# Beginning two up products and one down product of an expert layer between the transposed scores of the next block

## What was changed

Only ORDER changes. U.0.0 moves ahead of the transposed scores A3.1.1, U.0.1 behind them, and D.0.0 behind A3.1.3; they stood behind A4.1, F0h.0 and U.0.1. The rest of the list is the same sequence with its lines broken at other places. Since every engine follows the list, ScalarE's Silu of U.0.0 and U.0.1 move with the matmuls.

The diff, without the lines that only break elsewhere:

```diff
-    Sl.0-1 Sl.6 Sl.4 A3.0.0 A0b.1 A3.0.1-2 V.0 Y.0 A3.0.3 A1.1.0-1 A4.0 A1.1.2-3 A4t.0 A1.1.4 Sl.8 A1.1.5 Sl.2
-    Sl.5 A5a.0 A5b.0 A2.1 A3.1.4 F0s.0 F0a.0 A3.1.0 F0b.0 A3.1.1 F0c.0 A3.1.2-3 F0g.0 A4.1 U.0.0 A4t.1 A5a.1
-    F0h.0 U.0.1 D.0.0 A5b.1 U.0.2 F0s.1 F0d.0 U.0.3 D.0.1-2 F0a.1 U.0.4 F0b.1 D.0.3 F0c.1 U.0.5-6 R.0.0-2 F0e.0
...
+    Sl.0-1 Sl.6 Sl.4 A3.0.0 A0b.1 A3.0.1-2 V.0 Y.0 A3.0.3 A1.1.0-1 A4.0 A1.1.2-3 A4t.0 A1.1.4 Sl.8 A1.1.5 Sl.2 Sl.5
+    A5a.0 A5b.0 A2.1 A3.1.4 F0s.0 F0a.0 A3.1.0 F0b.0 U.0.0 A3.1.1 U.0.1 F0c.0 A3.1.2-3 D.0.0 F0g.0 A4.1 A4t.1 A5a.1
+    F0h.0 A5b.1 U.0.2 F0s.1 F0d.0 U.0.3 D.0.1-2 F0a.1 U.0.4 F0b.1 D.0.3 F0c.1 U.0.5-6 R.0.0-2 F0e.0 F0g.1 R.0.3
...
```

More of the change, by code:

```diff
@@ L51 @@
     A0s.0 P.0 A0a.0 K.0 A0b.0 Sh.0 W0.0 A1.0.0-1 Sh.1 A1.0.2-3 Sh.2 A1.0.4-5 A2.0 A0s.1 A3.0.4 Sl.3 A0a.1 Sl.7
-    Sl.0-1 Sl.6 Sl.4 A3.0.0 A0b.1 A3.0.1-2 V.0 Y.0 A3.0.3 A1.1.0-1 A4.0 A1.1.2-3 A4t.0 A1.1.4 Sl.8 A1.1.5 Sl.2
-    Sl.5 A5a.0 A5b.0 A2.1 A3.1.4 F0s.0 F0a.0 A3.1.0 F0b.0 A3.1.1 F0c.0 A3.1.2-3 F0g.0 A4.1 U.0.0 A4t.1 A5a.1
-    F0h.0 U.0.1 D.0.0 A5b.1 U.0.2 F0s.1 F0d.0 U.0.3 D.0.1-2 F0a.1 U.0.4 F0b.1 D.0.3 F0c.1 U.0.5-6 R.0.0-2 F0e.0
[L55 to L60, removed]
+    Sl.0-1 Sl.6 Sl.4 A3.0.0 A0b.1 A3.0.1-2 V.0 Y.0 A3.0.3 A1.1.0-1 A4.0 A1.1.2-3 A4t.0 A1.1.4 Sl.8 A1.1.5 Sl.2 Sl.5
+    A5a.0 A5b.0 A2.1 A3.1.4 F0s.0 F0a.0 A3.1.0 F0b.0 U.0.0 A3.1.1 U.0.1 F0c.0 A3.1.2-3 D.0.0 F0g.0 A4.1 A4t.1 A5a.1
+    F0h.0 A5b.1 U.0.2 F0s.1 F0d.0 U.0.3 D.0.1-2 F0a.1 U.0.4 F0b.1 D.0.3 F0c.1 U.0.5-6 R.0.0-2 F0e.0 F0g.1 R.0.3
+    D.0.4-5 U.0.7 F0h.1 Rb.0 U.0.8 D.0.6 R.0.4-5 U.1.0 R.0.6 D.0.7-8 R.0.7-8 F2.0 G0s.0 U.1.1-2 F0d.1 D.1.0 U.1.3
+    G0a.0 L.0 D.1.1 G0c.0 U.1.4 D.1.2 T.0 U.1.5 G0d.0 R.1.0 U.1.6 R.1.1 D.1.3 T.1 U.1.7 R.1.2 F0e.1 D.1.4 U.1.8
+    D.1.5 R.1.3 O.0.0 D.1.6 Rb.1 R.1.4 G0b.0 Ot.0 R.1.5-6 D.1.7-8 R.1.7-8 F2.1 G0s.1 O.0.1 G1.0.0 G0a.1 G1.0.1
+    Pk.0.0 O.0.2 O.0.4 G0c.1 G1.0.2 O.0.3 G0d.1 G1.0.3 Pk.0.1 G1.0.4 Pk.0.2 N.0 Pk.0.3-4 G2a.0 O.1.0 G0b.1 Ot.1
+    G2b.0 G1.1.0 O.1.1 G2c.0 O.1.2 Pk.1.0 O.1.3 G1.1.1 G3a.0 Pk.1.1 G1.1.2 O.1.4 Pk.1.2 G3b.0 G1.1.3 G3s.0 G1.1.4
+    Pk.1.3 G3c.0 Pk.1.4 G2a.1 G3d.0 G2b.1 G2c.1 G3a.1 G3b.1 G3s.1 G3c.1 G3d.1
 """
```

## What the kernel has to compute

```python
# x: (4, 512, 128); ctx_1024: (4, 154, 128); 16 heads of 8
x = x + tanh(g_xattn[0]) * L0_xattn(layernorm(x), ctx_1024)      # softmax attention over 154 keys
x = x + tanh(g_ffn[0])   * L0_ffn(layernorm(x))                  # router, 8 experts + 1 shared
x = x + tanh(g_xattn[1]) * L1_xattn(ctx_1024, layernorm(x))      # 5 learned positions a head
x = x + tanh(g_ffn[1])   * L1_ffn(layernorm(x))                  # one matrix of 8, chosen

def L0_ffn(x):
    logits = relu(xf @ Wr1 + br1) @ Wr2 + br2
    gates = softmax(logits)
    tg, ti = top_k(gates, 2)
    tg = softmax(tg / 2)
    out = silu(xf @ Ws1 + bs1) @ Ws2 + bs2
    for e in range(8):
        h = silu(xf @ We1[e] + be1[e]) @ We2[e] + be2[e]
        out = out + sum(tg * (ti == e), axis=-1)[:, None] * h
    return out
```

## Where the time went without the edit

| | |
|---|---|
| time, median of 3 | 152.27 us (151.5 to 153.19) |
| the profiled execution | 151.15 us, span of its slowest core 149.4 us |
| spans of the 8 cores | 147.1 to 149.4 us |
| busy: TensorE / VectorE / ScalarE / GpSimd | 105.7 / 92.1 / 54.7 / 27.4 us |
| mean granted TensorE clock | 0.764 to 0.802 of full speed |

### Its profile

The page is one execution under the profiler, slowest core; times in us unless marked ns, Lnnn a source line. Parts: engine busy times, 40 slices in busy tenths (PEclk is TensorE's granted clock), DMA queues, the critical chain, the costliest instruction groups (busy, mean ns, idle before and its releaser), DMA issues.

```text
span 149.4 us, 3034 instructions; the slowest of 8 cores (147.1 to 149.4 us)
## 1 busy us (share of the span) xinstructions
PE 105.7 (71%) x1137; PEld 81.1 (54%) x1137; DVE 92.1 (62%) x285; ACT 54.7 (37%) x150; POOL 27.4 (18%) x44
## 2 busy tenths in 40 slices
PE   6742929988599799999997995476581265960423
PEld 2241408855266689999866695465471264940212
DVE  3437879676624632577582262866978499789430
ACT  3070895612054758656638351111125020210000
POOL 7580039500104100410100000110056000100010
PEclk9996555999879999999999999655555567586555
DMA  5769999920000000000000599900029950000000
GB/s 133 131 132 342 302 238 279 230 64 0 0 4 0 2 4 0 0 4 0 7 0 11 111 202 241 309 19 4 11 92 236 355 201 0 7 0 18 0 0 18
DMA packets 11815, 13.84 MB, mean 93 GB/s; under 512 B 1927, under 2 KB 8728, under 8 KB 11801
## 3 DMA queue, kind: packets, MB, share of 16 engines
q1 hardware_dynamic: 11385, 13.26, 32.2%
q10 hardware_dynamic: 416, 0.39, 0.9%
HBM read 13.44 MB, written 0.21 MB: 91 GB/s over the span
## 4 chain that ended last, share of the span: by engine, by line
PE 29%; issue 28%; DVE 16%; DMA 12%; ACT 6%; SPq 5%; POOL 1%; POOLq 0%; DVEq 0%; ACTq 0%
PE DOWN L716 6%; DMA w1f<-in_w 6%; DMA OHR<-scratch_positions 5%; PE UP L706 5%; ACT W L439 3%; PE SUM L666 2%; PE SUM L664 2%; DVE OHM L1037 2%; PE MISC L549 2%; DVE cx L1073 2%; POOL rstd L340 1%; PE RING L639 1%; PE SUM L610 1%; PE RING L642 1%; SPq L283 1%
## 5 line engine op out<-in xcount | busy, mean ns | idle before, releaser
L485 ACT ACTIVATE hT<-UP,b1c 128x128 f32<-128x128 f32 x72 | 20.1, 372 | 8.7 <-PE UP L706 8.4
L340 POOL TENSOR_TENSOR rstd<-ve,mhalf 128x1 f32<-128x1 f32 x8 | 5.2, 655 | 86.8 <-DVE ve L778 86.8
L716 PE MATMUL DOWN<-W,hT 128*128 128x128 f32 x144 | 19.0, 280 | 0.0
L716 PEld LDWEIGHTS DOWN<-W,hT 128*128 128x128 f32 x144 | 17.1, 192 | 0.7 <-ACT hT L485 0.2
L743 PE MATMUL RING<-TAB,OHM 128*128 128x32 f16 x320 | 10.4, 188 | 9.6 <-issue 7.8
L743 PEld LDWEIGHTS RING<-TAB,OHM 128*128 128x128 f16 x320 | 10.2, 105 | 10.7 <-issue 8.3
L706 PE MATMUL UP<-xnTf,W 128*128 128x128 f16 x216 | 14.5, 219 | 0.0
L503 ACT ACTIVATE GV<-RING 128x256 f32<-128x256 f32 x10 | 3.8, 383 | 26.3 <-PE RING L746 26.3
L706 PEld LDWEIGHTS UP<-xnTf,W 128*128 128x128 f16 x216 | 13.1, 98 | 0.5
L746 PE MATMUL RING<-TAB,OHR 128*128 128x128 f16 x80 | 10.0, 306 | 0.0
L936 DVE TENSOR_REDUCE nmax<-RING 128x3 f32<-128x462 f32 (+1 forms) x12 | 6.8, 584 | 3.6 <-PE RING L624 2.9
(11 more groups left out here) (227 smaller groups left out, 219.3 us busy)
## 6 DMA issues: line engine op xcount, KB each, us to landing
OHM<-scratch_positions SPq DMA_DIRECT2D x10, 512.0 KB, 9.6
w1f<-in_w SPq DMA_DIRECT2D x3, 768.0 KB, 10.2
W<-in_w SPq DMA_DIRECT2D x3, 768.0 KB, 12.3
OHR<-scratch_positions SPq DMA_DIRECT2D x8, 160.0 KB, 6.8
W<-in_w SPq DMA_DIRECT2D x1, 512.0 KB
M<-in_mats SPq DMA_DIRECT2D x1, 440.5 KB
Wq<-in_wq ACTq DMA_DIRECT2D x1, 256.0 KB, 4.1
Wk<-in_wk SPq DMA_DIRECT2D x1, 256.0 KB, 4.8
```

The lines of the kernel that those rows point to most:

```text
L340: pool.tensor_tensor(rstd[:, b], ve[:, b], mhalf[:], ALU.pow).then_inc(rstd_ready, 1)
L485: last = act.activation(hT[:, i % HSLOTS, chunk], UP[:, i % 2, chunk], ACT.Silu, scale=1.0 / W1SCALE, bias=b1c[:, piece[2] * NC + c:piece[ ...
L716: last = pe.matmul(o, hT[:, i % HSLOTS, c * T:(c + 1) * T], W2[:, e, c, :], start=(c == 0), stop=(c == NC - 1))
```

## Timing with the edit

Slower: a run takes 4.3% more time than it did.

The changed kernel takes 158.49 us (157.98 to 159.85) against 152.73 us (151.5 to 154.12): the ratio is 1.043, 95% interval 1.031 to 1.056. It is slower by 5.8 us.

A forecast was written before the change was run, and what follows sets the result against it. TensorE was taken to bound the kernel between about 44 us and 92 us. A delay of 4.9 us, less 1.4 to 1.5 us given back, plus 0.3 us for the clock, led to 156.1 us, range 154.4 to 158.2.

The forecast's parts named there:

- Table loads: ScalarE, Exp and Silu of block 1 interleaved: five loads of 1.28 us where one was, last P V products 4.9 us later.
- Work given back: U.0.1 and D.0.0 leave the wait between the transpose and output product: 1.4 to 1.5 us come off.
- The third up product: Up product U.0.2 on TensorE, at 54.55 us before, was to start about 3.5 us later.
- No slack behind: Behind up product U.0.2 nothing has slack, so its delay of about 3.5 us was to reach the end.
- The step that failed: the clock: TensorE: 0.3 us added for a chance that the idle stretches lower its clock.
- The way to the other side: Exps after a Silu need no load, or waits hide loads: about 1.8 us off, 150.5 us; faster by over 1%: 4%.

## Looking back

### Why the prediction was wrong in size and right in direction

**The main cause.** Two things of like size make the kernel slower by 5.8 us (158.49 in place of 152.73 us). ScalarE must reload its table four more times, because Silu and Exp now alternate: 5.1 us of loads, of which about 2.8 us come on top, as the rest runs beside the work that TensorE now has ahead of P V. And the clock of TensorE falls to half behind the attention chain on seven of eight cores, for 6.8 us on six of them and 3.4 us on one: up to 3.1 us, 2.4 us in the mean of the cores. About 0.8 us more is the order itself. With both taken away (Identity in place of the two moved Silus, which needs no load between exponentials, and seven matmuls of zeros, whose results nobody reads, in the waits of the chain from the eviction of P V to the output product) the changed order took 153.2 us against 152.5 us, ratio 1.005 in place of 1.043.

**The forecast.** It gave 156.1 us, range 154.4 to 158.2, slower with 92%; measured were 158.49 us, 0.3 us above the range. It added 3.8 us to the 152.27 us that stood there before, and the rise was 5.8 us. Before itself had 152.73 us in the comparison, 0.46 us more than the forecast started from, so that the time fell just outside the range is in part chance; that the rise was a third too small is not.

**Table loads: right.** The forecast read one load of 1.28 us at the change from Exp to Silu, and another at 113.20 us where an Exp follows Silus, and counted five loads in place of one. The trace of the changed kernel has those five. It put the last two Exps 8.0 us behind the end of the first one (52.1 against 44.1), and they came 8.1 us behind (52.86 against 44.73). The eviction of P V, forecast 4.9 us later, came 5.0 us later (14.7 in place of 9.7 us behind the copy of the maxima).

**Work given back: right.** The forecast said that two of the moved pieces no longer stand between a transpose and the output product, and that this gives back 1.4 to 1.5 us. At full clock the way from the eviction to the copy of the first positions took 29.54 us in place of 31.0 us. Its sum of +3.5 us is what the changed kernel has when its clock is held: 44.1 us in place of 40.7 from the copy of the maxima to that of the positions, with matmuls of zeros in the waits. Core 7 of the unaided changed kernel, which escaped the low clock, had 44.25 us. The third up product, forecast 3.5 us later, started 4.3 us later on the slowest core, counted from the copy of the maxima, and 0.7 us of that is the output product at half clock (1.51 in place of 0.83 us).

**No slack behind: right as far as it shows.** From the copy of the maxima to that of the positions the mean over the cores went from 40.8 to 46.6 us, by the same 5.8 us as the time. From there to the end single cores took 66.3 to 69.0 us before and 62.7 to 68.7 after, so slack of 1 us could not be told.

**The step that failed: the clock.** The forecast added "0.3 us for a chance that the idle stretches lower TensorE's clock", a size that it took from no row. The clock fell on seven of eight cores. On five of them the way behind the eviction took 32.6 to 32.7 us in place of 29.54, so 3.1 us, ten times the term; the mean over all eight cores is 31.95 us, 2.4 us more. With 2.4 in place of 0.3 the forecast's sum is 158.2 us.

It was mis-sized twice over. First, it looked to idle stretches. The waits for the loads, of 1.62 and 0.96 us, are new, but they did not have to be filled to hold the clock behind the eviction, and the clock fell on six cores of a run that had no such loads. In the chain of eviction, transpose, normalisation, transpose and output product no wait is longer than 0.8 us; but it had lost the 32 matmuls that stood in its waits. TensorE was busy 2.57 of 4.40 us there, where before it was 4.28 of 5.10 us. Where that chain was left thin (the changed kernel, and the one with Identity) the clock fell on 13 of 16 cores; where it held the 32 matmuls (the kernel before, and the one with extra loads) it fell on none of 16; and with matmuls of zeros in it, in four runs, on none of 32. Second, the time is that of the slowest of eight cores: what counts is not the chance that one core drops but that any of them does.

**Which part did which.** With Identity in place of the moved Silus and so without the four extra loads, six of eight cores still fell to half clock, and the ratio was 1.025. With the extra loads put into the old order, none fell behind the eviction, and the ratio was 1.017. With all loads kept and seven matmuls of zeros in the chain, none fell, and the ratio was 1.019. So the move of the matmuls out of the chain lowers the clock, and the move of the Silus brings the loads. The loads in the waits ahead lowered the clock for 3.4 us on three cores of the run in the old order, but this did not show in the time to the eviction (12.8 to 12.9 us on these cores, 12.4 to 12.8 on the others), as the exponentials came late anyway.

**The way to the other side: ruled out.** The forecast's rival was that an Exp behind a Silu needs no new load, or that the loads hide in waits. The loads at 47.20 and 51.57 us, each ahead of an Exp, refute the first, and the eviction 5.0 us later the second.

**What a switch costs.** An Exp ends at 49.10, the load starts at 49.11, and the Silu starts at 50.41, so a switch costs 1.3 us here, the load of 1.28 us and next to nothing around it. The Trainium skill, "ScalarE: Activation LUTs", section "What ACT_TABLE_LOAD costs", gives about 1283 ns for the load and about 1380 ns for a drain, 2.66 us for each switch. The load agrees; no drain shows in this trace. By the page's figure four switches would be 10.6 us (an estimate) in place of the 5.1 us of loads measured; the measurement decides. The same page, section "Rules for kernel authors", says to group functions by table set and finish one set before the next. This case agrees: the order that breaks it pays four loads.

**The two levels of the clock.** In the traces the granted clock stands at 0.50 or 1.00, with values between only where a stretch holds a change. The Trainium skill, "TensorE: Matmul & The Clock Gate", section "What's actually happening", says that the clock is gated by how busy the engine has lately been, to half or full. The two levels agree, and so does the fall behind a thinly busy chain on 13 of 16 cores.

**What stays open.** Why core 7 kept its clock with the same chain, busy 2.58 of 4.40 us, is not shown. One difference that the trace shows is not followed up: the low clock that each core has ahead of the change, from about 40 us on, lasted 6.8 us on core 7 and 3.4 us on the other seven. In the run with Identity alone the four cores with the long one dropped later for only 3.4 us, and of the other four two dropped for 6.8 us and two not at all; so it is no full account, and no run tests it. Nor is the rest of 0.5% placed exactly: 0.8 us of it is seen up to the copy of the positions (41.5 in place of 40.7 us, on the cores with the short early drop), which is the matmuls now ahead of P V: 2.2 us more in front of the eviction, 1.5 us less behind.

### What to carry to other kernels

Before work is pulled forward, list the functions that ScalarE then runs in turn and count the changes between Exp and Silu: each cost 1.3 us here, on an engine that looked idle at 37% busy. Ask also what the moved matmuls leave behind: in a latency chain they filled waits of under 1 us, and without them the clock fell to half, which cost up to 3.1 us. On a time set by the slowest of eight cores, count a drop that some cores show as if it always came.

### What the runs showed of the hardware that was not expected

- No long wait was needed for the clock to fall: with waits of 0.69, 0.77 and 0.37 us between short matmuls the granted clock went to 0.50 (the changed kernel with Identity and so without the four loads). Seven 512-column matmuls of zeros (3, 3 and 1) in these waits kept it at 1.00 on all eight cores, and they cost nothing that shows: the way behind the eviction then took 29.5 to 29.7 us, as without them at full clock.
- Matmuls of zeros are free only where there is a wait: ten more in places that had none left made the eviction 2.1 us later.
- The drop differs between cores of one execution: six cores of the changed kernel had it from between 56.7 and 58.1 us on, one from 54.1 us, and one not at all. The way behind the eviction took 29.5 us without a drop, 31.1 us with one of 3.4 us, 31.8 us with the one from 54.1 us (6.8 us long, part of it over the waits of the chain) and 32.6 to 32.7 us with the others of 6.8 us.
- A change of table cost 1.28 us and no more: where its input was there, the next activation started 0.01 to 0.02 us behind the load.
